# A fused two-layer LoRA kernel: loads redistributed over three DMA queues, M1 ahead of f0A, no paired tiles at the end

## The chip, the cores and the metric

One core of a Trainium2 chip runs the kernel. The metric is the device time of the core in microseconds; the median of three runs stands for the kernel before.

## What is computed

x is (32, 32, 512) float32, taken as 1024 tokens of 512. Cut to what matters:

```python
# layer 0
Bx  = einsum('bni,bri->bnr', x, c0B[ids0])        # adapter of each batch row, rank 16
c   = einsum('bnr,bor->bno', Bx, c0A[ids0])       # (tokens, 512)
h   = c @ f0A^T per expert (8 x 16), gated by top-2 softmax of c @ f0Wr^T
x  += c @ f0W^T + f0b + 2 * (gated h) @ f0B       # per expert
# layer 1
c   = x @ c1W^T + 2 * (gated x @ c1A) @ c1B       # 8 experts, top-2, logits + 5 at ids1
d   = (gated c @ f1A) @ f1B                       # 4 experts, top-2
out = x + d
```

## The kernel before, in words

The tokens lie in 8 tiles of 128; a half is 4 tiles. The four engines each run one program, in the order in which it is written, and meet by semaphores. TensorE works in float32: a full float32 product costs two passes, and large products are instead split into a high and a low part in float32r (high x high, high x low, low x high), `split_products`. Each matrix that has to be contracted over its columns is first transposed on TensorE (`transposes`) into one of six PSUM banks; `FILLS` lists in what order the banks are filled, and `fill` waits until the former content has been taken. ScalarE makes the high part of each (`copy` into a float32r tile), VectorE the low part (`low`, line 498); `SPLITS` is their order.

Layer 0 needs only 128 columns per token: `h0` (h = 0, 1) multiplies the tokens by all 8 adapters' c0B rows (128), and VectorE's `H_half` masks those of other adapters with `mask0`, made of ids0. M1 is the product of c0A and f0W (`split_products` into `wide[1]`, 12 matmuls of 512 columns); M1_narrow is that of c0A with f0A and f0Wr (line 961). So x1T, the token activations after layer 0, comes from H, M1, gated a0 or a1 and f0B. `log0`, `log1_part` and `mid` are the logits and ranks; `gate0`, `gate1`, `gate2` are VectorE's top-2 gates; `y_back` transposes x back (line 899), and the last product, mixed by f1B, is added to it in the same bank.

For that last product the tiles 0 to 3 are handled in pairs: `mixed_T` transposes two tiles of 64 columns at once, so that one lies in partitions 0 to 63 and the other in 64 to 127, and `y` runs six matmuls of 64 rows for two tiles (line 910). The tiles 4 to 7 are stacked: `stacked_T` transposes each alone, the high part goes to partitions 0 to 63 and the low part to 64 to 127, and `y_stacked` runs two matmuls of 128 rows (lines 924 and 925).

TensorE's order at the front: six warm-up matmuls (line 819, data set by VectorE), transposes of c0B and x0 to x3, `spread_ids` (line 825, which brings the ids from 4 partitions to 128), `h0(0)` in two parts, f0W's transposes, f0A's, small and rows, M1 wide, M1 narrow, x4, x5, `log0(0)`, x6, x7, c1W's products (line 975), c1B's, f0B's and c1A's transposes, `h0(1)`, a0, f1B, `log0(1)`, `x1T(0)` and so on.

The loads: ScalarE's queue (q10 in the profile) has x0 and x1. SyncE's queue (q1) has the rest in this order: c0B, x2, x3, ids0, ids1, f0W (1 MB in rows of 2 KB), c0A, f0A, the five pieces of rows, x4 to x7 in one load, c1W, f0B, c1A, c1B, f1B. c0A, f0B and c1B are 256 KB in runs of 256 B (`four_rows`: 8 runs for each partition). x, c0B, f0A and c1A come in rows of 2 KB. GpSimd makes constants and then copies c0A, f0B, c1B and f1B into another order (`repack`, line 327).

Of the kernel before, what the change touches and what calls it, by code (L numbers as in the profile page):

```python
# [1050 lines left out]
```

## Time and profile before

| what | us |
|---|---|
| median of 3 runs (69.74 to 70.28) | 69.87 |
| the profiled execution's own time | 70.26 |
| its span, first to last instruction | 68.5 |
| TensorE busy | 63.3 (92%) |
| VectorE, ScalarE, GpSimd busy | 41.8, 29.9, 4.3 |
| DMA moved | 8.25 MB |

Of each row in the views: the start and length are in microseconds from the span's start, `x` is a count. A chain row says what the end of the kernel hung on in that stretch. The sequencers of SyncE and ScalarE are SPq and ACTq; PE is TensorE, DVE VectorE, ACT ScalarE, POOL GpSimd.

### The profile page before, as it was taken

What the parts mean: (1) busy time and instruction counts of PE and PEld (TensorE: products, weight loads), DVE (VectorE), ACT (ScalarE), POOL (GpSimd) and SP (SyncE); (2) the same over time, 40 slices, a digit from 0 to 9 for tenths busy, and PEclk for the clock granted to TensorE, in tenths of its full rate; (3) what the DMA queues carried; (4) which work ended last, traced back from release to release, by engine and by line L of the source; (5) the groups of instructions that cost most, each with busy time, mean ns of one, the idle gap of its engine ahead of it and who ended that gap; (6) DMA issues with size and microseconds to landing.
All of it is one profiled execution on the core that took longest, in us unless ns stands there. A gap on an engine that the chain in (4) does not pass through costs nothing.

```text
span 68.5 us, 1175 instructions
## 1 busy us (share of the span) xinstructions
PE 63.3 (92%) x406; PEld 56.3 (82%) x406; DVE 41.8 (61%) x176; ACT 29.9 (44%) x65; POOL 4.3 (6%) x17
## 2 busy tenths in 40 slices
PE   3996999899999999999999999999999999999900
PEld 3985999698999998798789999878998896867800
DVE  4205974991469950474779924899588849586120
ACT  0706994990589518678001006103010223759620
POOL 4500000300004600000000000000000000000000
PEclk9999999999999999999999999999999999999999
DMA  0998999999993000000000000000000000164982
GB/s 0 291 365 234 346 333 272 282 415 412 290 259 59 0 0 0 0 0 10 5 0 0 0 0 5 0 0 0 0 0 0 0 10 0 77 230 159 339 327 99
DMA packets 7330, 8.25 MB, mean 120 GB/s; under 512 B 4036, under 2 KB 4296, under 8 KB 7196
## 3 DMA queue, kind: packets, MB, share of 16 engines
q1 hardware_dynamic: 6892, 7.52, 35.0%
q10 hardware_dynamic: 432, 0.66, 2.7%
q8 instruction: 3, 0.05, 0.3%
q14 instruction: 3, 0.02, 0.1%
HBM read 6.07 MB, written 2.10 MB: 119 GB/s over the span
## 4 chain that ended last, share of the span: by engine, by line
PE 76%; DMA 13%; SPq 4%; issue 1%; ACT 1%
PE c L873 16%; DMA f0A_sb<-in_L_ffn_A_dram 13%; PE t L773 8%; PE w L783 5%; PE w L787 5%; PE w L791 5%; PE w L975 5%; PE c L899 3%; PE c L836 3%; PE c L883 3%; PE c L791 3%; PE c L787 3%; PE c L783 3%; PE c L773 3%; PE w L899 3%; PE c L961 1%
## 5 line engine op out<-in xcount | busy, mean ns | idle before, releaser
L873 PE MATMUL c<-Q,xT 128*128 128x204 f32 x64 | 11.9, 337 | 0.0
L873 PEld LDWEIGHTS c<-Q,xT 128*128 128x128 f32 x64 | 10.9, 190 | 0.1
L346 ACT ACTIVATE expd<-shifted 128x32 f32<-128x32 f32 (+2 forms) x8 | 1.8, 222 | 11.6 <-DVE shifted L626 8.7
L646 DVE SCALAR_TENSOR_TENSOR gated<-picked,inv,c 128x128 f32<-128x128 f32 x16 | 4.6, 344 | 0.1
L819 PE MATMUL w<-gatedT 128*128 128x128 f32 x12 | 2.9, 434 | 1.1 <-DVE gatedT L687 1.1
L659 DVE SCALAR_TENSOR_TENSOR xT<-c,bcol,xT 128x512 f32<-128x512 f32 x4 | 2.9, 748 | 1.5 <-PE c L791 1.5
L378 ACT CAST gatedT_hi<-t 128x512 fp32r<-128x512 f32 x2 | 1.2, 586 | 5.9 <-PE t L773 5.9
L975 PE MATMUL w<-ppT,c1W_sb 128*128 128x68 f32 x32 | 3.7, 273 | 0.0
L390 ACT COPY gatedT<-t 128x256 f32<-128x256 f32 (+1 forms) x3 | 1.3, 444 | 5.4 <-PE t L773 5.4
L659 DVE SCALAR_TENSOR_TENSOR xT<-w,bcol,xT 128x512 f32<-128x512 f32 x4 | 3.0, 749 | 1.1 <-PE w L791 1.1
L975 PEld LDWEIGHTS w<-ppT,c1W_sb 128*128 128x128 f32 x32 | 3.7, 192 | 0.0
L819 PEld LDWEIGHTS w<-gatedT 128*128 128x128 f32 x12 | 2.6, 330 | 1.1 <-DVE gatedT L687 1.1
L498 DVE TENSOR_TENSOR xTs_lo<-t,xTs_hi 128x512 fp32r<-128x512 f32 x4 | 2.6, 681 | 0.7 <-ACT xTs_hi L359 0.7
L498 DVE TENSOR_TENSOR gatedT_lo<-t,gatedT_hi 128x512 fp32r<-128x512 f32 x2 | 1.4, 692 | 2.5 <-ACT gatedT_hi L378 2.5
L394 ACT COPY x_sb<-w 128x512 f32<-128x512 f32 x4 | 2.4, 588 | 1.1 <-PE w L925 0.5
L498 DVE TENSOR_TENSOR f0WT_lo<-c,f0WT_hi 128x512 fp32r<-128x512 f32 x4 | 2.6, 684 | 0.4 <-ACT f0WT_hi L369 0.4
L498 DVE TENSOR_TENSOR xTs_lo<-c,xTs_hi 128x512 fp32r<-128x512 f32 x4 | 2.6, 683 | 0.1
L498 DVE TENSOR_TENSOR c0BT_lo<-t,c0BT_hi 128x512 fp32r<-128x512 f32 x1 | 0.7, 690 | 3.2 <-ACT c0BT_hi L397 3.2
L773 PE MATMUL c<-ident,x_sb 128*128 128x128 f32 x16 | 2.1, 276 | 0.5 <-DMA x_sb<-in_x_dram 0.5
L773 PE MATMUL t<-ident,gated 128*128 128x128 f32 x16 | 2.6, 276 | 0.0
L365 ACT COPY xT<-c 128x512 f32<-128x512 f32 x4 | 2.3, 612 | 0.7 <-DVE xTs_lo L498 0.7
L365 ACT COPY xT<-t 128x512 f32<-128x512 f32 x4 | 2.5, 616 | 0.3 <-DVE xTs_lo L498 0.3
(177 smaller groups left out, 152.8 us busy)
## 6 DMA issues: line engine op xcount, KB each, us to landing
out_dram<-x_sb SPq DMA_DIRECT2D x7, 256.0 KB, 2.5
f0W_sb<-in_L_ffn_W_base_dram SPq DMA_DIRECT2D x1, 1024.0 KB, 7.6
x_sb<-in_x_dram SPq DMA_DIRECT2D x1, 1024.0 KB, 8.3
c1W_sb<-in_L_cond_W_dram SPq DMA_DIRECT2D x1, 1024.0 KB, 11.3
x_sb<-in_x_dram ACTq DMA_DIRECT2D x2, 256.0 KB, 4.1
x_sb<-in_x_dram SPq DMA_DIRECT2D x2, 256.0 KB, 4.5
c0B_sb<-in_L_cond_B_dram SPq DMA_DIRECT2D x1, 256.0 KB, 3.1
c0A_sb<-in_L_cond_A_dram SPq DMA_DIRECT2D x1, 256.0 KB, 8.6
```

The lines of the kernel that those rows point to most:

```text
L365: nc.scalar.copy(xT[:, :, i * P:(i + 1) * P], cols(t, P)).then_inc(xT_ready, 1)
L498: return nc.vector.tensor_tensor(lo, full, hi.bitcast(F32), ALU.subtract).then_inc(lo_ready, 1)
L646: last = nc.vector.scalar_tensor_tensor(out=gated[:, tiles[k], :].rearrange("p (e r) -> p e r", r=R), in0=pk[:, k, :].unsqueeze(2).to_broa ...
L659: nc.vector.scalar_tensor_tensor(out=xT[:, j, s], in0=x1T_bank(h, j)[:, :], scalar=bcol[:, j:j + 1], in1=xT[:, j, s], op0=ALU.add, op1=ALU ...
L773: last = nc.tensor.transpose(dst[0:m, c * k:(c + 1) * k], s, ident[0:k, 0:k])
L783: nc.tensor.matmul(dst, a[c][0], b[c][0], start=start and c == 0, stop=False, skip_group_check=True)
L787: nc.tensor.matmul(dst, a[c][1], b[c][0], start=False, stop=False, skip_group_check=True)
L791: last = nc.tensor.matmul(dst, a[c][0], b[c][1], start=False, stop=stop and c == n - 1, skip_group_check=True)
L819: nc.tensor.matmul(wide[1][:, 0:P], gatedT1[:, 0:P], gatedT1[:, 0:P], start=True, stop=True)
L873: last = nc.tensor.matmul(cbank[i // TPB][:, o:o + NQ], xT[:, c, i * P:(i + 1) * P], Q[:, c, :], start=(c == 0 and i % TPB == 0), stop=(c ...
L899: nc.tensor.matmul(b[:, at:at + P], xT[:, c, i * P:(i + 1) * P], ident[:, :], is_transpose=True, start=(at == 0), stop=False, skip_group_c ...
L975: last = nc.tensor.matmul(wide[1][:, c * NPP:(c + 1) * NPP], c1W_sb[:, j, c * P:(c + 1) * P], ppT[:, j, :], start=(j == 0), stop=(j == C - ...
```

## The change

- The ids no longer go to 4 partitions over SyncE's queue. GpSimd issues two loads that broadcast both id lists to 128 partitions; `batch_row` and `spread_ids` are gone, and `lang_hit` is made later, in four pieces of 32 partitions.
- SyncE's queue: c0B, x1, half of x3's columns, half of f0W, x4, x5, f0A, rows, x6 and x7, f0B, c1A, c1W, c1B, f1B. ScalarE's: x0, x2, the other halves of x3 and f0W, and c0A last.
- c0A's high part is cast by GpSimd, ahead of its copy `c0A_er`; VectorE's low part waits for that.
- TensorE transposes x4 and x5 behind f0W, then makes M1 wide; f0A, small, rows, x6 and x7 follow, then M1 narrow, `h0(1)`, f0B, c1A, `log0(0)`, `log0(1)`, c1W's products. ScalarE's and VectorE's orders follow it. M1 narrow goes to bank t0.
- The warm-up is seven matmuls on a constant instead of six on a tile that VectorE sets.
- Tiles 0 to 3 are stacked like 4 to 7, so `mixed_T` and `y` are gone.

The core of the diff; a line of "..." marks what is left out.

```diff
-    FILLS = [["c0B", "x3", "small", "x5", "a0", "b0", "b1", "b2", "m6"],
-             ["x0", "f0A", "x4", "f1B", "a1", "m0", "m1", "m7"],
-             ["x1", "fW0", "rows"], ["x2", "fW1"], ["fW2", "x6", "c1A"], ["fW3", "x7", "f0B"]]
+    FILLS = [["c0B", "fW1", "small", "f0B", "a0", "b0", "b1", "b2", "m6"],
+             ["x0", "fW2", "rows", "c1A", "f1B", "a1", "m0", "m1", "m7"],
+             ["x1", "fW3", "x6"], ["x2", "x4"], ["x3", "x5"], ["fW0", "f0A", "x7"]]
...
             sp.dma_start(c0B_sb[:, :], er_rows(c0B)).then_inc(ld["c0B"], 16)
-            sp.dma_start(x_sb[:, 2, :], x_tok[:, 2, :]).then_inc(ld["x2"], 16)
-            sp.dma_start(x_sb[:, 3, :], x_tok[:, 3, :]).then_inc(ld["x3"], 16)
-            sp.dma_start(ids_i[:, 0:NB], ids0.rearrange("(a b) -> a b", a=1).to_broadcast([BPT, NB])).then_inc(ld["ids"], 16)
-            sp.dma_start(ids_i[:, NB:NB + TILES], ids1.rearrange("(i q) -> q i", q=BPT),
-                         allow_slow_non_contiguous=True).then_inc(ld["ids"], 16)
-            sp.dma_start(f0W_sb[:, :, :], f0W.rearrange("(k p) d -> p k d", p=P)).then_inc(ld["f0W"], 16)
-            sp.dma_start(c0A_sb[:, :, :, :].rearrange("p e j r -> p e (j r)"), four_rows(c0A)).then_inc(ld["c0A"], 16)
+            sp.dma_start(x_sb[:, 1, :], x_tok[:, 1, :]).then_inc(ld["x1"], 16)
+            sp.dma_start(x_sb[:, 3, 0:D // 2], x_tok[:, 3, 0:D // 2]).then_inc(ld["x3"], 16)
+            sp.dma_start(f0W_sb[:, 0:TPB, :], f0W_k[:, 0:TPB, :]).then_inc(ld["f0W"], 16)
+            sp.dma_start(x_sb[:, 4, :], x_tok[:, 4, :]).then_inc(ld["x4"], 16)
+            sp.dma_start(x_sb[:, 5, :], x_tok[:, 5, :]).then_inc(ld["x5"], 16)
             sp.dma_start(f0A_sb[:, :], er_rows(f0A)).then_inc(ld["f0A"], 16)
...
-            sp.dma_start(x_sb[:, HALF:TILES, :], x_tok[:, HALF:TILES, :]).then_inc(ld["xh1"], 16)
-            sp.dma_start(c1W_sb[:, :, :], c1W.rearrange("(p j) d -> p j d", j=C)).then_inc(ld["c1W"], 16)
+            sp.dma_start(x_sb[:, 6:8, :], x_tok[:, 6:8, :]).then_inc(ld["x67"], 16)
             sp.dma_start(f0B_sb[:, :, :, :].rearrange("p e j r -> p e (j r)"), four_rows(f0B)).then_inc(ld["f0B"], 16)
             sp.dma_start(c1A_sb[:, :], er_rows(c1A)).then_inc(ld["c1A"], 16)
+            sp.dma_start(c1W_sb[:, :, :], c1W.rearrange("(p j) d -> p j d", j=C)).then_inc(ld["c1W"], 16)
             sp.dma_start(c1B_sb[:, :, :, :].rearrange("p e j r -> p e (j r)"), four_rows(c1B)).then_inc(ld["c1B"], 16)
             sp.dma_start(f1B_sb[:, :, :, :].rearrange("p e j r -> p e (j r)"), four_rows(f1B)).then_inc(ld["f1B"], 16)
...
+            pool.dma_start(ids_i[:, 0, :], ids0.rearrange("(a b) -> a b", a=1).to_broadcast([P, NB])).then_inc(ld["ids"], 16)
+            pool.dma_start(ids_i[:, 1, :], ids1.rearrange("(a b) -> a b", a=1).to_broadcast([P, NB])).then_inc(ld["ids"], 16)
 
             def repack(k, src, dst):
                 pool.wait_ge(ld[k], 16)
                 nc.gpsimd.tensor_copy(dst, src[:, :, :, :].rearrange("p e j r -> p j e r")).then_inc(repacked, 1)
 
+            pool.wait_ge(ld["c0A"], 16)
+            nc.gpsimd.tensor_copy(c0A_split[0][:, :, :, :], c0A_sb[:, :, :, :].rearrange("p e j r -> p j e r")).then_inc(c0A_hi_made, 1)
             repack("c0A", c0A_sb, c0A_er[:, :, :, :])
...
             act.dma_start(x_sb[:, 0, :], x_tok[:, 0, :]).then_inc(ld["x0"], 16)
-            act.dma_start(x_sb[:, 1, :], x_tok[:, 1, :]).then_inc(ld["x1"], 16)
+            act.dma_start(x_sb[:, 2, :], x_tok[:, 2, :]).then_inc(ld["x2"], 16)
+            act.dma_start(x_sb[:, 3, D // 2:D], x_tok[:, 3, D // 2:D]).then_inc(ld["x3"], 16)
+            act.dma_start(f0W_sb[:, TPB:C, :], f0W_k[:, TPB:C, :]).then_inc(ld["f0W"], 16)
+            act.dma_start(c0A_sb[:, :, :, :].rearrange("p e j r -> p e (j r)"), four_rows(c0A)).then_inc(ld["c0A"], 16)
...
+            x_tile(0)
+            x_tile(1)
             dve.wait_ge(ld["ids"], 32)
+            nc.vector.tensor_copy(ids_f[:, :, :], ids_i[:, :, :]).then_inc(setup_step, 1)
+            x_tile(2)
             dve.wait_ge(setup_step, 3)
-            nc.vector.tensor_copy(ids_f[0:BPT, :], ids_i[:, :]).then_inc(ids_ready, 1)
-            for i in range(HALF):
-                x_tile(i)
-            dve.wait_ge(ids_spread, 1)
-            nc.vector.tensor_scalar(mask0[:, :], wide[1][:, ids_at:ids_at + NB], -float(R), part_f[:, 0:1], ALU.mult,
+            nc.vector.tensor_scalar(mask0[:, :], ids_f[:, 0, :], -float(R), part_f[:, 0:1], ALU.mult,
                                     ALU.add).then_inc(setup_step, 1)
-            nc.vector.tensor_tensor(lang_hit[:, :, :],
-                                    wide[1][:, ids_at + NB:ids_at + NB + TILES].unsqueeze(2).to_broadcast([P, TILES, E]),
-                                    expert_f[:, :].unsqueeze(1).to_broadcast([P, TILES, E]),
-                                    ALU.is_equal).then_inc(setup_step, 1)
+            x_tile(3)
...
             H_half(0)
             f0W_low(0)
-            low("c0A", c0A_split[1][:, :, :, :], c0A_sb[:, :, :, :].rearrange("p e j r -> p j e r"), c0A_split[0][:, :, :, :])
+            dve.wait_ge(c0A_hi_made, 1)
+            nc.vector.tensor_tensor(c0A_split[1][:, :, :, :], c0A_sb[:, :, :, :].rearrange("p e j r -> p j e r"),
+                                    c0A_split[0][:, :, :, :].bitcast(F32), ALU.subtract).then_inc(c0A_lo_made, 1)
             for j in range(1, C):
                 f0W_low(j)
+            x_tile(4)
+            x_tile(5)
             H_low(0)
             low("M1", M1[1][:, :], wide[1][:, :], M1[0][:, :])
-            x_tile(4)
-            x_tile(5)
+            x_tile(6)
+            x_tile(7)
+            for q in range(BPT):
+                s = slice(q * S, (q + 1) * S)
+                nc.vector.tensor_tensor(lang_hit[s, :, :], ids_f[s, 1, q:NB:BPT].unsqueeze(2).to_broadcast([S, TILES, E]),
+                                        expert_f[s, :].unsqueeze(1).to_broadcast([S, TILES, E]), ALU.is_equal)
+            H_half(1)
...
-            pe.wait_ge(warm_made, 1)
-            warm(6)
+            warm(7)
             pe.wait_ge(consts_made, 1)
             pe.wait_ge(ld["c0B"], 16)
             done("c0B", transposes(fill("c0B"), C, lambda c: c0B_sb[:, c * P:(c + 1) * P]))
             for i in range(HALF):
+                pe.wait_ge(ld[f"x{i}"], 32 if i == 3 else 16)
+                x_tile(i)
+            h0(0, range(0, TPB))
+            h0(0, range(TPB, HALF))
+            pe.wait_ge(ld["f0W"], 32)
+            for j in range(C):
+                f0W_T(j)
+            for i in (4, 5):
                 pe.wait_ge(ld[f"x{i}"], 16)
                 x_tile(i)
-            spread_ids()
-            h0(0, range(0, TPB))
-            h0(0, range(TPB, HALF))
-            pe.wait_ge(ld["f0W"], 16)
-            for j in range(C):
-                f0W_T(j)
+            chunks = [f"fW{j}" for j in range(C)]
+            pe.wait_ge(c0A_hi_made, 1)
+            last = split_products(wide[1][:, :], [(er(c0A_split[0], j), er(c0A_split[1], j)) for j in range(C)],
+                                  [part(f0WT, slice(None), j) for j in range(C)], True, True, "c0A", chunks, chunks)
+            last.then_inc(m1_wide_done, 1)
...
+            pe.wait_ge(ld["x67"], 16)
+            x_tile(6)
+            x_tile(7)
+
             pe.wait_ge(repacked, 1)
-            for n in ("f0A", "small"):
+            for n in ("f0A", "small", "rows"):
                 pe.wait_ge(emptied[fill_bank(n)], copied_count(n))
             for j in range(C):
-                last = nc.tensor.matmul(cbank[3][:, 0:N0], er(c0A_er, j), f0T_narrow[:, j, :], start=(j == 0), stop=(j == C - 1))
+                last = nc.tensor.matmul(tbank[0][:, 0:N0], er(c0A_er, j), f0T_narrow[:, j, :], start=(j == 0), stop=(j == C - 1))
             last.then_inc(m1_narrow_done, 1)
-            pe.wait_ge(ld["xh1"], 16)
-            x_tile(4)
-            x_tile(5)
+            pe.wait_ge(H_ready, 1)
+            h0(1, HALVES[1])
             pe.wait_ge(narrow_ready, 1)
+            pe.wait_ge(repacked, 2)
+            done("f0B", transposes(fill("f0B"), C, lambda j: er(f0B_er, j)))
+            pe.wait_ge(ld["c1A"], 16)
+            done("c1A", transposes(fill("c1A"), C, lambda c: c1A_sb[:, c * P:(c + 1) * P]))
             log0(0)
-            x_tile(6)
-            x_tile(7)
+            log0(1)
...
-            mixed_T("m0", 4, GROUPS[0])
+            stacked_T("m0", 4, GROUPS[0])
...
-            y_back([0, 1])
-            y(0, 0)
+            y_back([0])
+            y_stacked("m0", 0)
+            y_back([1])
+            y_stacked("m0", 1)
             y_back([2])
             gated_T("b2", 6, GROUPS[2])
             y_back([3])
             mid(2)
             stacked_T("m1", 7, GROUPS[1])
-            y(0, 2)
+            y_stacked("m0", 2)
+            y_stacked("m0", 3)
```

## Rows read from the trace of the kernel before

**Rows 1.** The page: span, and part 1, the busy time of each engine.

```profile
span 68.5 us, 1175 instructions
...
PE 63.3 (92%) x406; PEld 56.3 (82%) x406; DVE 41.8 (61%) x176; ACT 29.9 (44%) x65; POOL 4.3 (6%) x17
```

**Rows 2.** The chain that ended last, in order of time: start, us, what.

```profile
12.95 1.38 PE t L773 x8
...
14.62 0.97 PE w L783 x4
...
18.35 0.87 PE t L773 x8
...
65.19 0.37 ACT x_sb L473
```

**Rows 3.** Who waited for whom: total, times, longest.

```profile
ACT c0BT_hi L397 <- PE t L773: 2.2, 1, 2.2
...
PE c L773 <- DMA x_sb<-in_x_dram: 0.5, 1, 0.5
```

**Rows 4.** Timeline, TensorE and VectorE, 0 to 12: start, us, what.

```profile
1.05 2.93 PE L819 MATMUL w<-gatedT 128*128 128x128 f32 x12 [1.05 <-DVE gatedT L687]
...
7.51 0.31 PE L825 MATMUL w<-ids_f,batch_row 128*128 128x40 f32 x2
...
10.57 2.12 PE L773 MATMUL c<-ident,f0W_sb 128*128 128x128 f32 x16
...
6.64 0.17 DVE L698 CAST ids_f<-ids_i 4x40 f32<-4x40 int32 x1 [0.23 <-DMA ids_i<-in_itok_B_dram]
```

**Rows 5.** DMA issues, with size and time from issue to landing.

```profile
f0W_sb<-in_L_ffn_W_base_dram SPq DMA_DIRECT2D x1, 1024.0 KB, 7.6
...
c0A_sb<-in_L_cond_A_dram SPq DMA_DIRECT2D x1, 256.0 KB, 8.6
```

**Rows 6.** Timeline, SyncE's issues and GpSimd's copy of c0A.

```profile
2.83 0.41 SPq L284 DMA_DIRECT2D f0W_sb<-in_L_ffn_W_base_dram  x1
...
3.28 0.51 SPq L285 DMA_DIRECT2D c0A_sb<-in_L_cond_A_dram  x1
...
11.95 0.61 POOL L327 COPY c0A_er<-c0A_sb 128x512 f32<-128x512 f32 x1 [9.17 <-DMA c0A_sb<-in_L_cond_A_dram]
```

**Rows 7.** DMA in 1.7:2.5, 2.5:3.1, 7.5:8.5, 9.5:10.5, 11.5:12.5; MB, share.

```profile
q1 hardware_dynamic: 57, 0.12, 70.5%
q10 hardware_dynamic: 9, 0.02, 5.9%
...
q1 hardware_dynamic: 62, 0.13, 54.1%
q10 hardware_dynamic: 51, 0.10, 44.6%
...
q1 hardware_dynamic: 185, 0.36, 99.8%
...
DMA packets 652, 0.32 MB, mean 319 GB/s; under 512 B 564, under 2 KB 564, under 8 KB 652
q1 hardware_dynamic: 652, 0.32, 118.8%
...
DMA packets 140, 0.25 MB, mean 252 GB/s; under 512 B 16, under 2 KB 17, under 8 KB 140
q1 hardware_dynamic: 140, 0.25, 106.4%
```

**Rows 8.** The chain in the tail.

```profile
57.16 0.89 PE w L910 x6
...
58.05 0.59 PE c L899 x4
...
59.98 0.22 PE t L773 x2
...
63.78 0.23 PE w L924
```

More of the change, by code:

```diff
@@ L165, in adaln_ffn_two_layers @@
         tbank = [bank("t0"), bank("t1"), *cbank]
-        ld = {k: sem("ld_" + k) for k in ("c0B", "x0", "x1", "x2", "x3", "xh1", "c0A", "f0W", "f0A", "rows", "ids",
+        ld = {k: sem("ld_" + k) for k in ("c0B", "x0", "x1", "x2", "x3", "x4", "x5", "x67", "c0A", "f0W", "f0A", "rows", "ids",
                                           "f0B", "c1W", "c1A", "c1B", "f1B")}
@@ L378, in gated_T @@
                 nc.scalar.copy(gatedT[0][:, tokens(tiles)], t[:, 0:len(tiles) * P]).then_inc(hi_ready, 1)
-            def mixed_T(name, tiles):
-                t = take(name)
-                nc.scalar.copy(mixedT[0][:, halves(tiles)], t[:, 0:len(tiles) * ER4]).then_inc(hi_ready, 1)
             def stacked_T(name, tiles):
                 t = take(name)
-                nc.scalar.copy(stackedT[0:ER4, stacked(tiles)], t[0:ER4, 0:len(tiles) * P]).then_inc(hi_ready, 1)
+                nc.scalar.copy(stackedT[0:ER4, tokens(tiles)], t[0:ER4, 0:len(tiles) * P]).then_inc(hi_ready, 1)
             def gated_T1(name, tiles):
@@ L401, in _ @@
                 x_full(i)
-            f0W_chunk(0)
-            act.wait_ge(ld["c0A"], 16)
-            nc.scalar.copy(c0A_split[0][:, :, :, :], c0A_sb[:, :, :, :].rearrange("p e j r -> p j e r")).then_inc(hi_ready, 1)
-            for j in range(1, C):
+            for j in range(C):
                 f0W_chunk(j)
+            x_tile(4)
+            x_tile(5)
             H_half(0)
+            act.wait_ge(m1_wide_done, 1)
+            nc.scalar.copy(M1[0][:, :], wide[1][:, :]).then_inc(hi_ready, 1)
             t = take("f0A")
@@ L433, in _ @@
             nc.scalar.copy(f0BT[0][:, :], BT_full[:, :]).then_inc(hi_ready, 1)
+            t = take("c1A")
+            free("c1A", nc.scalar.copy(Q[:, :, 0:ER], cols(t, ER)))
+            exps(E, HALVES[0])
             act.wait_ge(qp_done, 1)
@@ L436, in _ @@
             nc.scalar.activation(c1BP[:, :], wide[1][:, bp_at:bp_at + NPP], ACT.Copy, scale=L1_SCALE).then_inc(qp_ready, 1)
-            t = take("c1A")
-            free("c1A", nc.scalar.copy(Q[:, :, 0:ER], cols(t, ER)))
             gated_T("a0", HALVES[0])
@@ L665, in gated_low @@
                 low_T(name, gatedT[1][:, s], gatedT[0][:, s], len(tiles) * P)
[L667 to L669 removed]
             def stacked_low(name, tiles):
[L672 removed]
+                low_T(name, stackedT[ER4:P, tokens(tiles)], stackedT[0:ER4, tokens(tiles)], len(tiles) * P, ER4)
             def gate0(h):
@@ L900, in y_back @@
                                          is_transpose=True, start=(at == 0), stop=False, skip_group_check=True)
-            def y(g, i):
-                pe.wait_ge(lo_ready, split_count(f"m{g}"))
-                s = halves(range(i, i + TPB))
-                pieces = [(slice(0, ER4), y_bank(i)), (slice(ER4, P), y_bank(i + 1))]
-                for a, b in ((0, 0), (1, 0), (0, 1)):
-                    for rows, bank_ in pieces:
-                        last = nc.tensor.matmul(bank_[:, :], mixedT[a][rows, s], f1BT[b][rows, :], start=False, stop=b == 1,
-                                                skip_group_check=True)
-                        if b == 1:
-                            last.then_inc(y_done, 1)
             def y_stacked(name, i):
@@ L981, in _ @@
             last.then_inc(qp_done, 1)
-            done("f0B", transposes(fill("f0B"), C, lambda j: er(f0B_er, j)))
-            pe.wait_ge(ld["c1A"], 16)
-            done("c1A", transposes(fill("c1A"), C, lambda c: c1A_sb[:, c * P:(c + 1) * P]))
-            h0(1, HALVES[1])
             gated_T("a0", 1, HALVES[0])
```

97 lines of the change are left out of this document (30 added, 67 removed).

## The prediction

> **What bounds the kernel now.** I read the busy shares first, then the chain that ended last, then TensorE's own waits. TensorE is busy for 63.3 of the 68.5 us [rows 1]; no other engine comes near that. From the transposes of f0A at 12.95 to the last output copy at 65.19 the chain is TensorE alone, piece after piece [rows 2], and its list of waits holds nothing longer behind the warm-up than 0.5 us, on x1's DMA [rows 3]. So the kernel is a row of TensorE work that starts when the data lets it. An edit counts only if it moves TensorE's work earlier, changes its amount, or opens a gap in it. Work of ScalarE, VectorE or GpSimd counts where TensorE would have to wait for it, and so does a DMA's landing.
>
> The front is where the order follows the loads. The h0 products end as the f0W transposes begin, at 10.57 [rows 4]; f0W was issued at 2.83 and took 7.6, so it landed at 10.43 [rows 5, 6]. c0A, behind it on SyncE's queue, was issued at 3.28 and took 8.6: it landed at 11.88, and GpSimd's copy of it ran at 11.95 [rows 5, 6]. M1's wide product needs it only at 14.62 [rows 2]: 2.7 us to spare.
>
> **The change, part by part.**
>
> *Ids.* The spreading matmul goes: two passes, 0.31 us with the drain of the second [rows 4], so 0.15 to 0.3 comes off TensorE; I take 0.15. GpSimd gives up one memset and one select and issues two broadcast loads to 128 partitions. No row shows a DMA from GpSimd. VectorE now waits for them behind x1's low part, with x2 and x3 behind the wait. Before, the wait ended at 6.64 [rows 4]. Bounds: nothing, if they land before VectorE is through with x1's low part, to 1 us if they land a microsecond and more behind it and hold x3's low part and h0. I take nothing. VectorE's four small lang_hit pieces lie beside transposes.
>
> *x1 and x3, f0W in halves.* The bytes are the same ones; each queue carries 1152 KB of the first 2304. x1 comes in second place on SyncE's queue instead of second on ScalarE's, so up to the 0.5 us wait goes. With the 0.15 of the spreading matmul h0 can end up to 0.65 earlier, near 9.9, if VectorE's low parts keep up. But f0W is late next: the engines are full meanwhile, so its landing at 10.43 moves only by what the ids' small packets cost it. Bounds for the start of the f0W transposes: 9.8 to 10.5. I take 10.0, a gain of 0.6. Two more ScalarE-queue issues and c0A's, 0.4 to 0.5 us each as on SyncE [rows 6], delay its table load, behind which it waited 2.2 us for TensorE [rows 3]: nothing.
>
> *Warm-up.* Seven instead of six matmuls, without the wait for VectorE's memset. Twelve passes took 2.93 us [rows 4], so 14 take 3.42; starting some 0.25 earlier they end 0.2 later. c0B's transposes follow a little later, and x1's wait behind them covers that: nothing.
>
> *Order at M1.* x4 and x5 are transposed between f0W and M1 (0.87 us [rows 2]), while f0A, small and rows (12.95 to 14.62, 1.67 us [rows 2]) move behind it. The amount is unchanged. With f0W's transposes starting at 10.0 and lasting 2.12 [rows 4], TensorE is ready for M1 at 10.0 + 2.12 + 0.87 = 13.0. That is 1.6 earlier than now, and everything then hangs on c0A.
>
> *c0A.* It moves to ScalarE's queue behind the second half of f0W, and its high part from ScalarE to GpSimd: 0.61 us if that costs what its other copy of the tile did [rows 6], and the er copy 0.61 later, which is needed only at the narrow product. So M1 can start at c0A's landing plus 0.65. To cost nothing c0A must land by 12.35. What stands beside it is new: SyncE's queue has x4, x5, f0A, rows, x6 and x7 waiting, all in 2 KB packets, while c0A is 1024 packets of 256 B, 64 for each of the 16 DMA engines. How do two queues share an engine? At the start c0B (SyncE, q1) and x0 (ScalarE, q10) have 128 packets each. By 2.5 only 57 of c0B's had gone when x0's began to run, and from 2.5 to 3.1 the two queues ran 62 and 51 [rows 7]. An engine does not finish one transfer's share before it turns to the other; it takes packets from both in turn. With equal packets that is fair. With unequal ones it is not: for each 256 B of c0A, 2 KB of SyncE's queue pass.
>
> The prices, from the same view: 185 packets in a microsecond of nearly all 2 KB make 0.998 x 16 / 185 = 0.086 us each, a floor, and the 2 KB ones alone 0.09. In the stretch 9.5 to 10.5 there are 564 small and 88 large in 19.0 engine-us; less 88 x 0.09 that is 0.020 for a small one. From 11.5 to 12.5, 124 large in 17.0 engine-us are 0.137 each [rows 7]. On each engine SyncE's queue has 8 packets of x4, 8 of x5, 8 of f0A, 4 of f1A and 16 of x6 and x7, 44 large; then small ones of f0B. So c0A needs 44 x (0.09 + 0.02) + 20 x 0.04 = 5.6 us from f0W's landing; at 0.137 it is 7.7. From 10.0 that gives 15.6 to 17.7. I take 15.8, nearer the lower price, which is that of most of the stretches. M1 then starts at 16.45, after 3.45 us of idle TensorE.
>
> *After M1.* From 14.62 to 65.19 there are 50.57 us of TensorE work [rows 2]; with 1.67 added and 0.87 taken away, 51.37. The narrow product waits for ScalarE's copies of f0A, small and rows, which lie beside the transposes of the same tiles and of x6 and x7 (1.67 + 0.87); without that cover it would cost some tenths. x6 and x7 come in 1 MB less behind than before and have landed by then. f0B, c1A and c1W are needed 8 to 12 us after M1 and land about when they did. The first gate runs beside log0(1) and c1W's products, so a0 is ready in time. Nothing.
>
> *No pairs at the end.* A pair of row-halved tiles costs 0.89 for six matmuls [rows 8], and the four transposes behind it take 0.59 where half of eight is 0.44 [rows 2, 8]: 1.04. Two stacked tiles cost four matmuls of 0.23 [rows 8], 0.93. Two such pairs: a gain of 0.2. m0 is transposed in four pieces instead of two, 0.11 each [rows 8]: a loss of 0.22. VectorE's low part doubles in columns, beside mid and back transposes. Together nothing, bounds -0.3 to +0.3.
>
> *Sum.* The last copy starts at 16.45 + 51.37 = 67.82 instead of 65.19: +2.6. The profiled execution took 70.26 for a span of 68.5, so 72.9; the median of the runs is 0.39 lower, 69.87, so **72.5 us**.
>
> **Forecast and rivals.**
>
> *1. c0A late (chance 0.56).* As above. With landings of 15.0 to 17.7 the change is +1.8 to +4.5. A second price may come on top: after 3.4 us without work TensorE may run its first passes as slowly as the warm-up's, 0.244 apart against 0.109 (0.87 for eight) [rows 2, 4]; both stretches stand at a granted clock of 1.0, the 2.4 GHz level, in the profile. Twelve passes like the warm-up's lose 1.6 us. I give it one chance in four.
>
> *2. c0A in time, no stall worth naming (0.34).* If an engine took a whole share of a transfer from one queue before turning to the other, c0A would come with x4 or x5. f0W at 10.0 to 10.4, x4 8 x 0.09 to 0.137, c0A 64 x 0.02, x5 as x4: 12.7 to 13.9. M1 at 13.0 to 14.5, so -0.8 to +0.7, mostly -0.3 by the middle of these: 69.6 us. The early mixing of the queues speaks against it; that c0A landed only 1.45 us behind f0W now [rows 5] speaks for it only in part, as it was alone on its queue then. This case divides into faster 0.10, same 0.21, slower 0.03.
>
> The Trainium skill ("DMA: Bandwidth & Descriptors", section "Queues, rings and completion order") has an engine drain a whole packet of some 9 to 17 descriptors from one ring before it switches. That is this rival's rule. The stretch 1.7 to 2.5 [rows 7], where x0 begins with less than half of c0B through, does not look like it.
>
> *3. Another wait decides (0.06).* The ids come late over GpSimd's queue and hold x2 and x3 on VectorE: h0 ends after 10.6, and from there each microsecond is one of the total: +0.7 to +1.5, 71.0 us.
>
> *4. Nothing moves (0.04).* f0W and the DMA total decide alone, and the gain at x1 goes into waiting for f0W, 69.9 us.
>
> **How the numbers follow.** About 1% (0.7 us) is what a measurement of this kernel can tell from no change. Slower: 0.56 + 0.03 + 0.06 = 0.65; faster 0.10; same 0.25. The predicted time is that of case 1. The range must take in most of case 1, with some of its slow passes, and most of case 2: 69.5 leaves out its faster part (0.1), 74.3 the far end of case 1 (0.08). Case 1's own range is 71.7 to 74.3.
>
> **What would show it.** In the changed profile: TensorE's longest wait stands at its first M1 product, on c0A's high part, and GpSimd's copy before it waits for the DMA of c0A; its issue-to-landing time is 12 to 15 us instead of 8.6; q10's share while it runs is far below q1's in bytes and alike in packets. The wait for x1 is gone, f0W's transposes start at 9.8 to 10.5. From M1 to the last copy 51.4 us pass. The tail shows no 0.59 piece. I am wrong if c0A lands before 13: then the queues share otherwise, and the gain of the front comes through. If GpSimd's cast lasts much over 0.61, or VectorE waits for ids after 8, a term of mine is off.

## The result, and the profile after

The changed kernel takes **75.39 us** (median of 5 runs, 74.78 to 76.61) against 69.87 (median of 5, 69.63 to 70.29): ratio **1.0744 [1.0659, 1.0829]**, slower by 5.5 us by the medians, by 5.2 by the ratio. The forecast was 72.5 with a range of 69.5 to 74.3. The direction came out, the size didn't: the time lies 1.1 us above the range. The profiled execution took 76.50, and every run of the changed kernel had a mean granted clock of 0.97 to 0.98, where the profiled run of before had 1.0; that matters for one term below.

The page of the changed kernel first. TensorE's busy time rose by 1.9 us over [rows 1], the span by 6.2, so most of the loss is waiting. A queue q0 is new; it stands at 2.0% of the DMA engines' time for 64 packets.

```profile
span 74.7 us, 1178 instructions
...
PE 65.2 (87%) x404; PEld 58.4 (78%) x404; DVE 43.3 (58%) x177; ACT 29.6 (40%) x64; POOL 6.4 (9%) x18
...
q0 software_dynamic: 64, 0.03, 2.0%
```

The chain that ended last (start, us, what). In [rows 2] it was TensorE from 12.95 on. Now it goes back to ScalarE's issue of c0A: one DMA of 15.77 us, GpSimd's copy, and then M1, whose three products take 2.01, 1.67 and 0.92 us where the first took 0.97 before [rows 2]. The last copy starts at 71.85 instead of 65.19.

```profile
2.65 15.77 DMA c0A_sb<-in_L_cond_A_dram
...
18.48 0.62 POOL c0A_hi L316
19.14 2.01 PE w L763 x4
21.15 1.67 PE w L769 x4
22.82 0.92 PE w L773 x4
...
59.03 0.59 PE t L753 x4
...
71.85 0.37 ACT x_sb L455
```

The waits (total, times, longest). Against the one 0.5 us on a DMA in [rows 3], TensorE has three behind the warm-up: on c0A's high part, on x3's low part (VectorE), and on x3 itself. What held the low part stands in the timeline below: VectorE waited 3.55 us for the ids.

```profile
PE w L763 <- POOL c0A_hi L316: 2.6, 1, 2.6
...
PE w L773 <- DVE xTs_lo L480: 2.4, 1, 2.4
...
PE c L753 <- DMA x_sb<-in_x_dram: 0.8, 1, 0.8
```

The timeline of the front shows the two stalls in order. The ids, issued at 2.41 and 3.08, are cast at 11.38, where [rows 4] had 6.64. h0's last product starts at 12.97, the f0W transposes at 13.56 (10.57 in [rows 4]), M1 at 19.14.

```profile
2.16 0.46 ACTq L328 DMA_DIRECT2D f0W_sb<-in_L_ffn_W_base_dram  x1
2.41 0.68 POOL L308 DMA_DIRECT2D ids_i<-in_itok_B_dram  x1 [0.24 <-issue]
...
11.38 0.20 DVE L675 CAST ids_f<-ids_i 128x64 f32<-128x64 int32 x1 [3.55 <-DMA ids_i<-in_itok_B_dram]
...
12.97 0.75 PE L773 MATMUL w<-xTs_lo,c0BT_hi 128*128 128x256 f32 x4 [2.40 <-DVE xTs_lo L480]
...
13.56 0.65 PE L753 MATMUL c<-ident,f0W_sb 128*128 128x128 f32 x4
...
18.48 0.61 POOL L316 CAST c0A_hi<-c0A_sb 128x512 fp32r<-128x512 f32 x1 [14.84 <-DMA c0A_sb<-in_L_cond_A_dram]
...
19.12 1.07 DVE L690 TENSOR_TENSOR c0A_lo<-c0A_sb,c0A_hi 128x512 fp32r<-128x512 f32 x1 [3.56 <-POOL c0A_hi L316]
```

The issues with their time to landing. f0W took 7.6 in [rows 5]; its halves took 8.8 and 10.4, so the later one landed at 2.16 + 10.4 = 12.56 instead of 10.43. c0A took 15.8 instead of 8.6.

```profile
f0W_sb<-in_L_ffn_W_base_dram SPq DMA_DIRECT2D x1, 512.0 KB, 8.8
f0W_sb<-in_L_ffn_W_base_dram ACTq DMA_DIRECT2D x1, 512.0 KB, 10.4
...
c0A_sb<-in_L_cond_A_dram ACTq DMA_DIRECT2D x1, 256.0 KB, 15.8
...
ids_i<-in_itok_B_dram POOLq DMA_DIRECT2D x2, 16.0 KB, 7.5
```

DMA in 7:8, 11:12 and 13:14 (packets, MB, share of 16 engines' time). In 7:8 the engines are full, but all three queues together move 128 packets, where SyncE's alone moved 185 in [rows 7]; 27 packets of q0 take half of the time. In 11:12 and 13:14 q1 (SyncE, 2 KB) and q10 (ScalarE, c0A's 256 B coming in) run the same number of packets, 162 and 162, 130 and 130; in 12:13 and 14:15 it is 189 and 183, 175 and 171. In the 18 slices of 0.2 us from 11.0 to 14.6 the two never differ by more than 8 packets, with 20 to 43 each. From 15 on SyncE's queue, then mostly in small packets itself, runs more (338 to 180 in 15:16); what sets the shares there no run shows.

```profile
DMA packets 128, 0.22 MB, mean 218 GB/s; under 512 B 13, under 2 KB 30, under 8 KB 128
...
q0 software_dynamic: 27, 0.02, 62.7%
q10 hardware_dynamic: 52, 0.10, 30.6%
q1 hardware_dynamic: 49, 0.10, 30.1%
...
q1 hardware_dynamic: 162, 0.30, 77.1%
q10 hardware_dynamic: 162, 0.10, 30.9%
...
q1 hardware_dynamic: 130, 0.23, 88.6%
q10 hardware_dynamic: 130, 0.03, 17.1%
```

Work in one-microsecond windows around M1; the last three columns are the granted clock, the DMA share and GB/s. M1's passes run at 0.5, the 1.2 GHz level, behind 2.6 us without work.

```profile
19.00:20.00 1.00, 0.86 (x2) 0.77 (x3) 0.88 (x1) 0.00 (x0) 1.00 (x3) 0.62 1.01 398
20.00:21.00 1.00, 1.00 (x4) 0.72 (x4) 1.00 (x3) 0.00 (x0) 0.66 (x1) 0.50 1.11 324
21.00:22.00 1.00, 1.00 (x4) 0.81 (x3) 1.00 (x3) 0.00 (x0) 0.00 (x0) 0.50 0.86 196
22.00:23.00 1.00, 1.00 (x5) 0.77 (x4) 1.00 (x2) 0.00 (x0) 0.00 (x0) 0.67 0.42 95
```

Two theories came out of this. **A:** c0A's small packets take turns with SyncE's large ones, and c0A is late. **B:** the ids' load to 128 partitions eats DMA time, and holds x3, VectorE and f0W. The rivals: that GpSimd's queue is what is slow, that c0A's place rather than its packets counts, that the fallen clock is the cost. Medians are of all runs of a kernel, ratios of its undisturbed runs alone; where no ratio is given, too few of those were left for an interval.

### The profile page after: what moved, and what is told of

Same layout as the page of the kernel before. It is cut to its first block, busy times and chain, and to the rows that moved or that the text cites. A ratio compares the mean times of both kernels' runs of the same rounds, so it can differ in the third digit from the quotient of the medians.

```text
span 74.7 us, 1178 instructions
## 1 busy us (share of the span) xinstructions
PE 65.2 (87%) x404; PEld 58.4 (78%) x404; DVE 43.3 (58%) x177; ACT 29.6 (40%) x64; POOL 6.4 (9%) x18
## 4 chain that ended last, share of the span: by engine, by line
PE 70%; DMA 21%; ACTq 2%; POOL 1%; ACT 0%; issue 0%
DMA c0A_sb<-in_L_cond_A_dram 21%; PE c L842 15%; PE w L763 7%; PE t L753 6%; PE w L769 6%; PE w L773 5%; PE w L937 5%; PE c L852 3%; PE c L773 3%; PE c L763 3%; PE c L769 3%; PE c L811 2%; PE w L868 2%; PE c L868 2%; PE c L753 2%; PE w L880 1%
## 5 line engine op out<-in xcount | busy, mean ns | idle before, releaser
L480 DVE TENSOR_TENSOR xTs_lo<-c,xTs_hi 128x512 fp32r<-128x512 f32 x7 | 4.6, 682 | 1.0 <-ACT xTs_hi L350 1.0
L356 ACT COPY xT<-c 128x512 f32<-128x512 f32 x7 | 3.9, 606 | 2.6 <-DVE xTs_lo L480 2.6
L773 PE MATMUL w<-xTs_lo,c0BT_hi 128*128 128x256 f32 (+1 forms) x12 | 2.5, 328 | 2.4 <-DVE xTs_lo L480 2.4
L753 PE MATMUL c<-ident,x_sb 128*128 128x128 f32 x28 | 3.8, 275 | 0.8 <-DMA x_sb<-in_x_dram 0.8
L763 PE MATMUL w<-f0WT_hi,c0A_hi 128*128 128x512 f32 x4 | 2.0, 657 | 2.6 <-POOL c0A_hi L316 2.6
L350 ACT CAST xTs_hi<-c 128x512 fp32r<-128x512 f32 x7 | 3.9, 605 | 0.8 <-PE c L753 0.8
L803 PE MATMUL w<-const-float32-1.0 128*128 128x128 f32 x14 | 3.3, 430 | 0.8 <-PEq L998 0.8
L773 PEld LDWEIGHTS w<-xTs_lo,c0BT_hi 128*128 128x128 f32 x12 | 1.8, 188 | 2.8 <-DVE xTs_lo L480 2.6
L753 PEld LDWEIGHTS c<-ident,x_sb 128*128 128x128 f32 x28 | 3.1, 141 | 1.0 <-DMA x_sb<-in_x_dram 1.0
L803 PEld LDWEIGHTS w<-const-float32-1.0 128*128 128x128 f32 x14 | 3.1, 330 | 0.7 <-issue 0.7
## 6 DMA issues: line engine op xcount, KB each, us to landing
f0W_sb<-in_L_ffn_W_base_dram ACTq DMA_DIRECT2D x1, 512.0 KB, 10.4
```

What stands on the lines that cost most here:

```text
L350: nc.scalar.copy(xTs[0][:, :, i * P:(i + 1) * P], cols(t, P)).then_inc(hi_ready, 1)
L356: nc.scalar.copy(xT[:, :, i * P:(i + 1) * P], cols(t, P)).then_inc(xT_ready, 1)
L480: return nc.vector.tensor_tensor(lo, full, hi.bitcast(F32), ALU.subtract).then_inc(lo_ready, 1)
L753: last = nc.tensor.transpose(dst[0:m, c * k:(c + 1) * k], s, ident[0:k, 0:k])
L763: nc.tensor.matmul(dst, a[c][0], b[c][0], start=start and c == 0, stop=False, skip_group_check=True)
L773: last = nc.tensor.matmul(dst, a[c][0], b[c][1], start=False, stop=stop and c == n - 1, skip_group_check=True)
```

## Experiments: which loads cost it

**e1_ids_sync**: the ids' two loads on SyncE's queue instead of GpSimd's.

```diff
-            pool.dma_start(ids_i[:, 0, :], ids0...to_broadcast([P, NB]))
-            pool.dma_start(ids_i[:, 1, :], ids1...to_broadcast([P, NB]))
             sp.dma_start(x_sb[:, 3, 0:D // 2], ...)
+            sp.dma_start(ids_i[:, 0, :], ids0...to_broadcast([P, NB]))
+            sp.dma_start(ids_i[:, 1, :], ids1...to_broadcast([P, NB]))
```

> Theory A (c0A's landing sets the start of M1, because its 64 small packets per DMA engine take turns with 2 KB packets of SyncE's queue; the ids' packets on GpSimd's queue only delay it, and TensorE's clock falls after the wait): f0W lands near 10.5 instead of 12.56, c0A 5.9 behind it at 16.4, M1 starts at 17.1, the clock still falls for some 3.4 us: about 73.3 us. Theory B (the ids' packets are the whole cause; without them c0A is in time): h0 ends near 10, c0A lands before 13, about 69.5 us.

Measured: median 77.12 (74.77 to 78.28; the run at 74.77 had a granted clock of 0.995, the others 0.933 to 0.955). The loads took 6.5 and 8.0 us, VectorE waited 3.3 us for them, and f0W landed at 12.36. Both forecasts missed. Another queue doesn't mend it, so GpSimd's queue isn't the cause. On SyncE's queue the price shows otherwise: in 6:7 and 7:8 q1 ran 59 packets each, at 4.0% of the engines' time, and yet all queues together moved 86 and 115 GB/s.

**e2_c0A_sync**: c0A on SyncE's queue behind its half of f0W. **e3_both_sync**: that and e1's edit.

```diff
-            act.dma_start(c0A_sb..., four_rows(c0A))
             sp.dma_start(f0W_sb[:, 0:TPB, :], ...)
+            sp.dma_start(c0A_sb..., four_rows(c0A))
```

> Theory A: c0A lands by about 13, M1 starts as soon as TensorE is ready for it, at 16.5, since the ids still hold h0 for 2.4 us; no wait of 2.6 and no fall of the clock: about 71.0 us. Theory B: c0A's place changes nothing, about 75 us.

> Both taken back. Theory A and B alike: h0 ends near 10, f0W's transposes start at 10.0 to 10.5, M1 at 13.0 to 13.8, the 50.9 us behind it as in the changed kernel at full clock: about 69.0 us, at most 69.9. If the reordering of TensorE's work has a price of its own, more than 70.

e2: 73.24 (73.06 to 74.68), 1.0501 [1.0476, 1.0527]. c0A landed at 2.58 + 11.5 = 14.1, and M1 started without a wait at 17.43; the wait for the ids was still there, 3.2 us. So A is worth 2.15 us beside B, which still stands; the clock had fallen in e2's profile too, behind the wait for the ids (0.50 from 13 to 15). e3: 72.01 (71.94 to 72.98), 1.0366 [1.0298, 1.0434], 3 us more than I had for it: with the ids merely on another queue, TensorE waited 2.10 us up to 12.44 as before.

**e4_c0A_2kb**: the changed kernel, c0A read as 128 packets of 2 KB, still last on ScalarE's queue.

```diff
-            act.dma_start(c0A_sb... "p e j r -> p e (j r)"), four_rows(c0A))
+            act.dma_start(c0A_sb... "p e j r -> p (e j r)"), c0A.rearrange("e (q f) r -> (e q) (f r)", f=32))
```

> c0A stays last on ScalarE's queue and comes in 128 packets of 2 KB instead of 1024 of 256 B (its elements then lie in another order, so the output is not the reference's). Theory A: 8 packets per engine take turns with 8 of x4, c0A lands about 1.5 us behind f0W, near 14, M1 starts at 16.5 without a wait: about 71.0 us. If it is ScalarE's queue or the last place that makes c0A late, and not the size of its packets: about 75 us.

Measured: 73.38 (71.87 to 74.44). c0A landed at 2.65 + 12.1 = 14.75 instead of 18.42, M1 started at 17.73 with no wait for it. That is 1.8 us behind f0W's landing (2.16 + 10.8) instead of 5.9. Same queue, same place, same bytes: it is the size of the packets that made c0A late.

**e6_before_extra**: the kernel *before*, with GpSimd's two loads of the ids added, into a tile that nobody reads; only GpSimd waits for them, at its end.

```diff
+            pool.dma_start(ids_x[:, 0, :], ids0...to_broadcast([P, NB]))
+            pool.dma_start(ids_x[:, 1, :], ids1...to_broadcast([P, NB]))
```

> The kernel before, with the two broadcast loads of GpSimd added into a tile that nobody reads. If their packets cost the DMA engines 24 us in all, 1.5 us on each, as the changed kernel's profile has it: f0W lands near 12 instead of 10.43 and TensorE waits for it: +1.3 to +1.7 us, about 71.4 us. If they only come late and do not slow the others: no change, 69.9 us.

Measured: 72.14 (71.84 to 72.61), **1.0347 [1.03, 1.0395]**. No work waits for these loads, and they cost 2.45 us, more than the 1.3 to 1.7 expected. A row of its issue times and one of its waits say where: f0W took 9.5 instead of 7.6 [rows 5], and TensorE waited for it.

```profile
f0W_sb<-in_L_ffn_W_base_dram SPq DMA_DIRECT2D x1, 1024.0 KB, 9.5
...
PE c L779 <- DMA f0W_sb<-in_L_ffn_W_base_dram: 2.0, 1, 2.0
```

**f1_ids4**: the changed kernel with the ids as before (four partitions, spread by a matmul, and VectorE's wait for them ahead of x0's low part). **f2_ids4_c0A_sync**: the same and c0A on SyncE.

```diff
-            pool.dma_start(ids_i[:, 0, :], ids0...to_broadcast([P, NB]))
-            pool.dma_start(ids_i[:, 1, :], ids1...to_broadcast([P, NB]))
+            sp.dma_start(ids_4[:, 0:NB], ids0...to_broadcast([BPT, NB]))
+            sp.dma_start(ids_4[:, NB:NB + TILES], ids1.rearrange("(i q) -> q i", q=BPT))
+            spread_ids()
```

> The changed kernel with the ids as before: two small loads to 4 partitions behind x3's half on SyncE's queue, and the spreading matmul. c0A stays last on ScalarE's queue. Theory A (two causes, of which the last to end counts: the broadcast of the ids to 128 partitions costs the DMA engines 1.5 to 2 us, whichever queue issues it; c0A takes turns with 2 KB packets): h0 ends near 10, f0W lands at 10.0 to 10.5, c0A 5.9 behind it at 16.2, M1 starts at 16.8: 72.5 us, with a slow clock in M1 up to 73.5. Theory B (only the ids' broadcast): M1 at 13 to 14, about 69.5 us.

> As f1, and c0A on SyncE's queue behind its half of f0W. Theory A: both causes gone, c0A lands by 12.5, M1 starts at 13.0 to 13.6: 69.0 us, 0.7 below the kernel before. If the order at M1 or the halves of f0W have a price that the other two hid: 70 us or more.

f1: **72.19** (71.93 to 72.97), 1.0377 [1.0308, 1.0446]. h0 ended at 10.73, c0A landed at 15.04, TensorE waited 2.07 for it, M1 at 15.76, last copy at 67.26: this is case 1 of the forecast, and near its time. f2: 70.36, of four runs at 69.37, 69.88, 70.85 and 71.01; c0A landed at 11.3, M1 began at 14.19 without a wait. With both causes gone the kernel is still no faster than before (69.59 beside it). f2's chain goes back to the ids, which landed at 7.96. The chain of f1 up to the end of M1, two of its waits, and the line of f2's ids:

```profile
2.64 12.40 DMA c0A_sb<-in_L_cond_A_dram
15.10 0.62 POOL c0A_hi L326
15.76 1.19 PE w L775 x4
16.95 1.12 PE w L781 x4
18.07 1.09 PE w L785 x4
...
PEld w L781 <- DVE c0A_lo L706: 0.3, 1, 0.3
...
PEld w L785 <- DVE f0WT_lo L490: 0.3, 1, 0.3
...
2.54 5.42 DMA ids<-in_itok_B_dram
```

The two by two, medians: changed 75.39; ids as before 72.19 (-3.20); c0A on SyncE 73.24 (-2.15); both 70.36 (-5.03, where the sum of the two would be -5.35). The granted clock was 0.97 to 0.98 in the changed kernel's runs and 0.95 to 0.97 in e2's, but 0.99 to 1.0 in f1's and f2's, so the step of the ids has the clock's gain in it.

**f3_ids_rows**: the changed kernel; GpSimd's two loads have the same shape but read the first 128 B of 128 different rows of x.

```diff
-            pool.dma_start(ids_i[:, 0, :], ids0...to_broadcast([P, NB]))
-            pool.dma_start(ids_i[:, 1, :], ids1...to_broadcast([P, NB]))
+            pool.dma_start(ids_i[:, 0, :], x_tok[:, 0, 0:NB].bitcast(I32))
+            pool.dma_start(ids_i[:, 1, :], x_tok[:, 1, 0:NB].bitcast(I32))
```

> The changed kernel with GpSimd's two loads taking the first 128 bytes of each of 128 token rows of x, instead of the same 128 bytes 128 times (so the ids are not the ids and the output is not the reference's): packets of the same number and size from addresses that differ. If the price lies in the one address that all packets read: f0W lands near 11, the wait for the ids goes, c0A lands near 17: 73.5 us. If it lies in small packets of GpSimd's queue as such: no change, 75.4 us.

Measured: 74.23 (72.48 to 74.91; the fastest at a granted clock of 1.0, the other three at 0.976). The median is only 1.2 better than the changed kernel's, but the DMA rows of the whole profile and of 7:8 are plain: 64 packets cost 0.2% of the engines' time instead of 2.0%, and the microsecond 7:8 moves 353 GB/s instead of 218.

```profile
q0 software_dynamic: 64, 0.03, 0.2%
...
DMA packets 214, 0.35 MB, mean 353 GB/s; under 512 B 30, under 2 KB 53, under 8 KB 214
...
q0 software_dynamic: 46, 0.02, 8.4%
```

Only the addresses differ, so the price of the packets lies in all of them reading one address. The rest of B, that even such loads land late (6.1 us; TensorE waited 1.35), stays with a wait that the change made new.

**f4_before_c0A_act**: the kernel before, c0A on ScalarE's queue behind x1.

```diff
-            sp.dma_start(c0A_sb..., four_rows(c0A))
             act.dma_start(x_sb[:, 1, :], x_tok[:, 1, :])
+            act.dma_start(c0A_sb..., four_rows(c0A))
```

> The kernel before with c0A moved to ScalarE's queue behind x1, and nothing else. Theory A: it takes turns with x3 and f0W, f0W lands 0.5 us later, c0A itself at 12.5 to 13, before the 14.6 at which M1 needs it: 69.7 to 70.4 us. If a load of small packets on the second queue is late wherever M1 stands: above 71 us.

Measured: 70.35 (70.05 to 71.03), 1.0108 [1.0044, 1.0173]. Started early, c0A was in time (1.65 + 10.3 = 11.95); its turns delayed f0W by a microsecond (8.6 instead of 7.6). The 0.75 us is small but clear of noise.

## Experiments: clock, halves, tail

**e5_filler**: 12 of the warm-up's matmuls (24 passes) ahead of the wait for c0A. **g3_filler5**: five of them.

```diff
             chunks = [f"fW{j}" for j in range(C)]
+            warm(12)   # g3: warm(5)
             pe.wait_ge(c0A_hi_made, 1)
```

> The changed kernel with 12 matmuls of the warm-up (24 passes, 2.6 us) ahead of the wait for c0A's high part. Theory A with the clock as a price of its own: M1 still starts at 19.1, but its 12 matmuls take 2.8 us instead of 4.6: 73.6 us. If M1's slowness comes from something else (VectorE's low parts, shared memory): no change, 75.4 us.

> The changed kernel with 5 warm-up matmuls (1.1 us) ahead of the wait for c0A's high part instead of e5's 12. They end at 17.5 at the latest, before any landing of c0A seen so far. If the clock's fall costs 1 to 1.9 us in the changed kernel as between the runs of e3, e4 and f3, and the filler holds it off: 73.5 to 74.4 us. If it costs nothing there: 75.4 us.

e5: 75.27 (74.91 to 76.09), 1.0773 [1.0723, 1.0822]. g3: 75.75 (75.2 to 75.89), 1.0849 [1.079, 1.0908]. Neither is measurably other than the change. In e5's profile the clock stayed at 1.0, but the filler itself lasts to 18.83, when M1 begins: what it gives in clock it can take in time. In g3's the clock fell earlier, to 0.70 in 14:15 and 0.50 from 15 to 17, behind the 3.0 us wait for the ids, and M1 ran at 1.0. The clock can fall behind either stall, so a filler at one of them doesn't settle what the fall costs the median. What it costs M1 the profiles do show: M1 takes 3.31 us in e5's (18.83 to 22.14, below), 3.40 in f1's (15.76 to 19.16) and 3.41 in e1's (18.62 to 22.03), all at 1.0, where the changed kernel's took 4.61. From M1 to the last copy 51.40 us pass in e5's, 51.48 in e1's and 51.50 in f1's, against 52.71. So the low clock costs 1.2 to 1.3 us there.

```profile
18.83 1.10 PE w L763 x4
19.93 1.12 PE w L769 x4
21.05 1.09 PE w L773 x4
```

**e7_before_stacked**: the kernel before with only the tail changed (no pairs).

```diff
-            mixed_T("m0", 4, GROUPS[0])
+            stacked_T("m0", 4, GROUPS[0])
-            y_back([0, 1])
-            y(0, 0)
+            y_back([0])
+            y_stacked("m0", 0)
+            y_back([1])
+            y_stacked("m0", 1)
-            y(0, 2)
+            y_stacked("m0", 2)
+            y_stacked("m0", 3)
```

> The kernel before with the tiles 0 to 3 stacked instead of paired, and nothing else. The prediction's term: 0, bounds -0.3 to +0.3 us, so 69.6 to 70.2 us. Rival: the 0.15 behind each pair is not won back and the four transposes of m0 cost 0.22 or more, +0.3 us or above.

Measured: 69.54 (12 runs) against 69.69 (17 runs), 0.9953 [0.9918, 0.9989]: 0.15 us gained by the medians, 0.3 by the ratio, inside the forecast's bounds.

**g2_before_halves**: e7 with f0W in halves on the two queues, the second behind x1. **g1_old_loads**: f2 with x and f0W loaded whole, as before; TensorE's new order and the stacked tail stay.

```diff
 g2, on e7:
-            sp.dma_start(f0W_sb[:, :, :], ...)
+            sp.dma_start(f0W_sb[:, 0:TPB, :], ...)
+            act.dma_start(f0W_sb[:, TPB:C, :], ...)
 g1, on f2:
-            sp.dma_start(x_sb[:, 1, :], ...)
-            sp.dma_start(x_sb[:, 3, 0:D // 2], ...)
-            sp.dma_start(f0W_sb[:, 0:TPB, :], ...)
+            sp.dma_start(x_sb[:, 2, :], ...)
+            sp.dma_start(x_sb[:, 3, :], ...)
+            sp.dma_start(f0W_sb[:, :, :], f0W_k)
-            act.dma_start(x_sb[:, 2, :], ...)
-            act.dma_start(x_sb[:, 3, D // 2:D], ...)
-            act.dma_start(f0W_sb[:, TPB:C, :], ...)
+            act.dma_start(x_sb[:, 1, :], ...)
```

> e7 (the kernel before, all tiles stacked at the end) with f0W in halves on both queues. If both queues together bring f0W sooner without delaying x: up to 0.3 us below e7, 69.2 us. If ScalarE's half of f0W takes turns with x2 and x3 on SyncE's queue, h0 ends up to 1 us later: 70.0 to 70.5 us.

> f2 with x1, x2, x3 and f0W loaded as before, each whole and f0W on SyncE's queue alone; TensorE's new order stays. If the spread over two queues is what delays x3 and with it h0: h0 ends near 10.6 again, M1 starts at 13.7 to 14, 69.6 us or less. If the new order at M1 has the price: 70.4 us as f2.

g2: 70.20 (12 runs), 1.0058 [1.0022, 1.0094], 0.66 above e7 by the medians, 0.7 by the two ratios. Its profiled run (71.42, the longest of the twelve) shows the mechanism at its largest: f0W's half on ScalarE's queue takes turns with x2 and x3, and TensorE waits for x3 up to 8.34, then 0.75 us more for the ids behind it.

```profile
PE t L765 <- DMA x_sb<-in_x_dram: 1.4, 1, 1.4
```

g1: **69.25** (10 runs, 68.76 to 71.13) against 69.74 (23 runs), **0.9901 [0.9858, 0.9944]**: the fastest version of all. f0W's transposes begin at 10.26, and M1 has no wait for c0A or for a low part: in the chain it stands from 14.10 to 16.86, 2.76 us.

```profile
10.26 0.65 PE L763 MATMUL c<-ident,f0W_sb 128*128 128x128 f32 x4
...
11.53 0.61 POOL L327 CAST c0A_hi<-c0A_sb 128x512 fp32r<-128x512 f32 x1 [8.76 <-DMA c0A_sb<-in_L_cond_A_dram]
...
14.10 0.93 PE w L773 x4
...
15.95 0.91 PE w L783 x4
```

## Why the prediction was wrong in size and right in kind

**The step that failed is "Ids: I take nothing", bounds nothing to 1 us.** It cost about 3.2 us (change against f1; some 1.2 of that may be the clock) and 2.45 in the kernel before, where no work waited (e6). The prediction said itself that f0W's landing moves by what the ids' small packets cost, and then gave that cost no figure. I looked at who waits for the loads; what they cost is the DMA engines' time: 2.0% of 16 x 74.7 us is 24 engine-us for 64 packets, 0.37 us each, against 0.086 for a 2 KB one [rows 7]. That is 1.5 us of all sixteen engines, in the stretch in which x3 and f0W were coming in. Two more things followed: VectorE's wait held x3's low part until 11.38, and c0A, which is counted from f0W's landing, moved with it.

The sum, by its own terms, in the profiled execution. M1 was to start at 16.45 and started at 19.14, 2.69 late: f0W landed at 12.56 rather than 10.0 (+2.56), c0A came 5.86 behind it rather than 5.8 (+0.06), copy and start took 0.72 rather than 0.65 (+0.07). From M1 to the last copy 52.71 us passed rather than 51.37: M1's own products took 4.61 rather than 2.80 (+1.8), the rest 48.10 rather than 48.57 (-0.5).

Of the +1.8 the clock has 1.2. The other 0.6 is a second term that I had left out: c0A's low part is VectorE's work behind GpSimd's high part, so when c0A is late TensorE waits for it inside M1, and for f0W's low parts behind it on VectorE. f1 shows the two waits, 0.34 and 0.32 us, at full clock; in g1, where c0A was early, M1 takes 2.76. The -0.5 is the transposes of f0A, small and rows. I had them at 1.67 (12.95 to 14.62 [rows 2]), but that stretch held waits, as f0A's load landed only at 12.90; the same work took 1.20 in the changed kernel, from 23.75 to 24.95.

```profile
3.83 9.07 DMA f0A_sb<-in_L_ffn_A_dram
```

**c0A** was right in mechanism: 5.86 us behind f0W against 5.6 to 7.7 with 5.8 taken, and 5.4 to 5.8 in f1, f3, e1, e5 and g3. That packets are taken in turn is shown by the equal counts, by e4 (larger packets, same place: 3.7 us sooner) and by e2. That the size fits so well is luck in part. I had all 64 packets of an engine still to come at f0W's landing; in the changed kernel q10 ran 744 of 1024 from 12.56 to 18.42, 46 an engine, so 0.126 us from one to the next instead of my 5.6 / 64 = 0.088. In f1 it was 685 in 5.40 us, again 0.126. And the prediction names f0W's landing as 10.43, moved only by the ids' cost, but counts c0A from 10.0 without a reason; in f1 it was 9.64.

Rival 2, a whole share of a transfer at a turn, is out. The Trainium skill ("DMA: Bandwidth & Descriptors", section "Queues, rings and completion order") has an engine drain a packet of some 9 to 17 descriptors from one ring before it switches. The trace doesn't bear that out here: if an engine stayed 9 to 17 packets with one queue, the counts of 0.2 us slices should scatter by more than the 8 packets seen. Nor is it rival 2's rule, as the prediction has it: turns of 9 to 17 would not have let c0A's 64 packets an engine through at once, and would have given a late c0A as well.

**The slow passes** were a term of 1.6 us with a chance of one in four. They came, at a granted clock of 0.5 and not at 1.0 as the warm-up's, and cost 1.2 in M1. All five runs had the lower clock. What it costs the median isn't shown by an experiment: e5 kept the clock at 0.996 or more in three of four runs and their times, 74.91 to 75.34, are those of the change. Runs of one and the same kernel at either clock differ by 1.0 (e3), 1.5 (e4: 73.38 against 71.87) and 1.9 (f3: 74.37 against 72.48), so between 1 and 2 us is likely, though each of these rests on a single run at one of the levels and the landings differ between runs; f1, at 0.99 to 1.0, has some of its 3.2 us advantage from that.

**Rival 3** was given 0.06 and 71.0, as a case that would stand in place of case 1. Its mechanism came true beside case 1, not instead of it: h0 ended at 13.56. I had treated as alternatives what adds up. The prediction's own signal for this, VectorE waiting for the ids after 8, is the row at 11.38.

**The front's gain of 0.6** from x1 and the halves didn't come. With the ids out of the way (f1) f0W landed at 9.64 and its transposes began at 10.73, no sooner than 10.57 [rows 4]. Whole loads began them at 10.26 (g1). g2 against e7 puts the halves at +0.66. The Trainium skill (same page, section "Issuing engines are not separate DMA queues") says that issuing on several engines only saves the issue time and that the transfers interleave; f1, g1 and g2 agree that nothing is gained, and g2 lost 0.7 us. f2 to g1, which takes the halves and the split of x back, is 1.1 by the medians, but f2's four runs are 1.6 apart.

**TensorE's order** (x4, x5 ahead of M1) was forecast to bring readiness at 13.0; f1 was ready at 13.69, g1 started M1 at 14.10 against 14.62. That is no gain by itself, since the work that stood ahead of M1 now stands behind it. What the order can give is the 0.47 us of waiting around f0A that it covers; g1's gain fits that, its 0.3 us sooner start of f0W's transposes and the tail, less a wait of 0.42 us for x5, but no run isolates the order. **The tail** was forecast at nothing within 0.3 and measured at 0.15 to 0.3 gained. The signal that I named for the tail was wrong: the changed chain has a piece of 0.59 (59.03), which is m0's four transposes; I had them at 0.44. **After M1** 51.37 was forecast, and f1 has 67.26 - 15.76 = 51.50; the two terms above, +0.6 and -0.5, hide each other in it.

Still open: the clock's price in the median of the changed kernel, what makes the clock fall behind one stall and not behind another (see below), and what TensorE's order is worth alone.

## What to carry to other kernels

Price an added load by the time its packets take on the DMA engines and by what all queues together move while it runs (in e1 only the second shows it), not by its bytes or by who waits for it; a small tile that all partitions read from one address is better read once and spread by an engine. A transfer in small packets belongs on the queue with the others it must keep up with, or ahead of them: on a second queue it gets one small packet for each large one. When a load comes late, count the conversions behind it too. And ask of two rivals whether they can both happen.
